# Masked queries from GpSimd to ScalarE, late gated products of the last group to VectorE, two sets of tiles for the third norm, and new orders on all five engines

## The chip, the cores and the metric

The kernel runs on one core of one Trainium2 chip. The metric is the device time of one execution in microseconds. Before the change three runs gave 496.95 us as the median, 493.89 us as the lowest and 501.56 us as the highest.

The core's engines run side by side, each through its own list of instructions in a fixed order: PE (TensorE, matrix products; PEld are its weight loads), DVE (VectorE), ACT (ScalarE), POOL (GpSimd), and SP, which issues most transfers. An engine whose next instruction must wait for a semaphore holds up everything behind it in its list.

## The reference, cut to what matters

The input `x` is 32 batches of 128 rows of 128 numbers, `ctx` has the same shape. Three sublayers follow each other, each as `x = layernorm(x + sublayer(x))`:

```
att   = softmax((x Wq^T)(x Wk^T)^T) / sqrt(128) @ (x Wv^T)                    # self attention, one head
x     = layernorm(x + att)
# eight heads of 16, q = x, k = v = ctx; ig, fg: gates from [q, k, v]
log_D = cumsum(log_sigmoid(fg))[s] - cumsum(...)[t] + ig[t]   (t <= s)
D     = exp(log_D - max_t log_D)
C     = (q_h k_h^T / 4) * D ;  h = C / (max(|sum C|, exp(-max)) + eps) @ v_h
x     = layernorm(x + layernorm_per_head(h) * out_w)
# mixture of 8 experts, the best 2 of each row by |x W_A[e]^T|
y_e   = (silu(x W_A[e]^T W_B[e]^T) * (x W_up[e]^T)) @ W_down[e]^T
x     = layernorm(x + sum over the two of w_e y_e)
```

## The kernel before, in words

The 32 batches are worked on in eight groups of four. Groups are gathered in units of 2, 3, 2 and 1 groups (`UNITS`). For units 0 to 2 the rows are routed: each row is scattered to the blocks of its two experts in device memory (indirect transfers by POOL, L751), the blocks are loaded back, put through their expert (`gu`, L1021, and `down`, L1036), stored, and gathered back (indirect transfers by POOL, L768), two gathers for each batch. Then DVE adds them to `x2` (`combine`, L1626 and L1629), and the third norm follows: statistics on DVE (`stats`, L1637 and L1644), four small operations on POOL (`rstd3`, L776, L678, L680, L780), four scalings on ACT (`finish`, L1217), and a store by SP. Unit 3, the last group, isn't routed: all eight experts run on all its rows (`all gate`, `all up`, `all down`; each in two halves f = 0 and 1), and weights that are zero for the experts not chosen do the rest.

In the second sublayer the scores of four heads at a time come from one product of 64 rows. For that, POOL multiplies the transposed rows `x1T` of a batch by a mask of heads into the tile `qmask` (128x512, L709), once for each of the 32 batches; `qmask` has two buffers, so batch i waits for the score products (`qk`, L942) of batch i-2. The decay matrix is built in the single bank `psM` (L923, L924), which ACT empties (`decay`, L1145); the same bank serves `x2T` and the routing scores (`hidsq`, L1182). DVE multiplies scores and decay (`cmat`, L1361). POOL also has the power functions of the head norm (`hrstd`, L718, then `hscale`, L725), whose result DVE waits for (`hn`, L1389).

For the last group, ACT takes the tanh of the gate product, DVE makes the silu (L1557), and the gated product of half 0 is one DVE operation that reads PSUM (L1565). That of half 1 goes another way: ACT copies the `up` product out of PSUM into the tile that the trace calls `cin` (L1232), and POOL multiplies (L787, written to `res` or `xin`).

The third norm has one set of small tiles, so its POOL part for group g waits until ACT has read those of group g-1 (`y_ready`, in `rstd`).

The order of the steps isn't computed while the kernel runs. Each engine has a string in `ORDER`; each letter stands for the next step of one lane of work (a: self attention of a group, k: masked queries, m: decay, q: scores, u: weighted values, n: head norm, h: routing scores, g and d: the two halves of an expert block, f: gathers, combines and the third norm of a unit, e and o: the last group's experts), and `walk` writes the steps out in that order. Waits inside the steps keep the data right; the strings alone decide who stands behind whom.

Of the kernel before, what the change touches and what calls it, by code (L numbers as in the profile page):

```python
# [5 lines left out]
ALU = mybir.AluOpType  # L6
# [25 lines left out]
    "T": "apaaaapppppapappjpppppppppajqajmaaamamujaumqamumumqumauajqaauauaqqmjmamjmuahumqhumuhaqmjhuamuaahuaum"  # L32
         "ajqmqamjumuauqhumqhmahjumuahmqajahuauaqjrmmmmuahuamuqhumqhmuhaamjhaauuaauqjmamamuxmugqjghmauhujmqdhg"
         "umuadghqxmjhuamuamqdmamuguadqguahudmqghamdghxjmdghdgmauhdgdgxujqrdgdgdgdguaxujqdmgmdgmdamgdagaaxuhgd"
         "guadmqdaghdumudhqjmuhaumxqjgguhdgjuqdgxmdgdgdmgmdgxumdgudhqgmduhgdmguhqxmdggdhdgmdghxudgdgurdgdgxqdg"
         "dgduudgxgddggdgdgxdhdgegdgdedexhggedgdgxedgdhdgehdggxedgdedghedgxgedodggedgdgxededgegdgodgxedgdgdedg"
         "eedoeeeoeeeoeeeoeeeeeoo",
    "A": "aaaaapappppppppppppajajmaamaaumuammumunmumauajauaunamamjammuhumhumunhamjhuamuaauhunmaamjamumuuhunmhm"
         "ahumjhuamjaahuunammmamuahuwmuhunmhmuhaamhjaauuaunjamammuxumgghmauhunmjhdumuagdhgxmjhuamunmadmmuguaau"
         "gdhuamdnghmdghxmdghdgmauhdgdgxudgdgdjgdguxunajwdmgmdgmdamgdagaxuagdhgudamdghdumundhmuhuamxgjgdguhunj"  # L40
         "dgxmdgdgdmgmdgxumdgudhgmdufhgdmgunhxmfdggdhdgmdghxudgdgudgdgxdgdgduwudngxgddggdgdgxdhdgegdgddexhgged"
         "gdgxedgdhdghdggxedgdedghedgxgdfdggedfgdgxededwgfgdgdgxedgdgdedgedeeeeeeeeeeefff",
    "V": "pvappppaiaiavjjjqaqvaqqanqqanjqqjnavqnqajnqaqqaqhnhjqjqnhanhqvaqnjqqnanqahqnjhqjhjqhrnrqnaqvnqaqwahn"
         "qqhaqwhnjqhjanvjaqqnanqaqgghjnqqjnqhhqgghjvnqqanqqnggaqnghaqhganhgghrggrggjqqwjgngjqgqwgngngaaggqqag"
         "hnqqahnhqqjfgjggnhgfqfgngqnggffgqqgffffhgfqgqhjngghgnghrggrggqqgwgwngggnggnggeggeehggggefghfgefhggff"
         "gefffghrggeffefggeffgfgfwewgoggoegegggeoeeeoefefofeefefoeefeffoffof",
# [41 lines left out]
def decoder_kernel(nc, x, ctx_in, wq, wk, wv, igate_w, igate_b, fgate_w, fgate_b, out_w,  # L88
# [45 lines left out]
    with ExitStack() as ctx:  # L134
# [209 lines left out]
        bn6c = sb("bn6c", [S, G, 6])  # L344
        mv3 = sb("mv3", [S, G, 2])
        var3 = sb("var3", [S, G])
        rstd3 = sb("rstd3", [S, G])
        negmean3 = sb("negmean3", [S, G])
        nmr3 = sb("nmr3", [S, G])

# [1320 lines left out]
```

## Time and profile before

| | us |
|---|---|
| three runs: median, lowest, highest | 496.95, 493.89, 501.56 |
| profiled execution, its own time | 495.58 |
| its span, first to last instruction | 493.8 |
| PE busy | 400.6 |
| DVE busy | 357.4 |
| POOL busy | 292.0 |
| ACT busy | 244.1 |
| mean granted TensorE clock | 0.926 of full |

Busy time is the time in which an engine has an instruction running. What it does not show is which of the engines the others wait for; that changes along the span. Until about 350 us attention, heads and expert blocks of several groups run interleaved; from 350 to 450 us mostly expert blocks of units 1 and 2; from 450 us on the gathers of unit 2, the last group's experts and the last three norms.

### The profile page before, as it was taken

To read this page: it belongs to the slowest core of one execution; us is meant where nothing else is said; L and a number is where in the kernel's file an instruction comes from. 1 tells how busy PE (TensorE), PEld (TensorE's weight loads), DVE (VectorE), ACT (ScalarE), POOL (GpSimd) and SP (SyncE) were. 2 spreads that over 40 slices of the span, in tenths; PEclk is the share of its full clock that TensorE was granted. 3 is DMA by queue.
4 is the path that set the end of the run, shared out by engine and by line. 5 is a ranking of instruction groups with operands and counts; after the bars stand their busy time and mean duration, and the time that the engine had idled before them with its cause. 6 is when DMAs were issued, how large, how long until landed. Compare 5 with 4: busy or idle time off the path is not lost. (4 is left out here: it accounts for less than half of the span.)

```text
span 493.8 us, 9063 instructions
## 1 busy us (share of the span) xinstructions
PE 400.6 (81%) x2682; PEld 281.7 (57%) x2706; DVE 357.4 (72%) x1076; ACT 244.1 (49%) x600; POOL 292.0 (59%) x319
## 2 busy tenths in 40 slices
PE   6858869887868879999869987998969889799840
PEld 4735435453434545567748655867857667586530
DVE  1744797798787887988897769988844478875860
ACT  2565464754644655665455635665523533653222
POOL 7241554566398863553588897744582477515771
PEclk9997997999878979999999997999987989899985
DMA  8980101001033012223544542756856757461111
GB/s 196 293 247 1 44 0 44 2 1 44 1 118 106 29 55 65 82 80 124 196 162 145 207 126 96 236 188 228 293 182 228 230 173 261 164 215 33 49 42 43
DMA packets 61361, 62.10 MB, mean 126 GB/s; under 512 B 6640, under 2 KB 49152, under 8 KB 61312
## 3 DMA queue, kind: packets, MB, share of 16 engines
q1 hardware_dynamic: 57728, 54.17, 33.0%
q0 software_dynamic: 3584, 7.35, 5.1%
q8 instruction: 22, 0.36, 0.3%
q14 instruction: 27, 0.22, 0.1%
HBM read 16.34 MB, written 14.88 MB: 63 GB/s over the span
## 5 line engine op out<-in xcount | busy, mean ns | idle before, releaser
L1021 PE MATMUL psG<-xsT,expert_w 128*128 128x128 f32 x616 | 85.9, 287 | 1.0 <-DMA expert_w<-wts 1.0
L1021 PEld LDWEIGHTS psG<-xsT,expert_w 128*128 128x128 f32 x616 | 79.7, 202 | 7.1 <-issue 4.0
L1036 PE MATMUL psT<-expert_w,hidden_rows 128*128 128x128 f32 x308 | 52.8, 296 | 16.4 <-DVE hidden_rows L1618 14.6
L1036 PEld LDWEIGHTS psT<-expert_w,hidden_rows 128*128 128x128 f32 x308 | 43.7, 200 | 38.5 <-DVE hidden_rows L1618 27.6
L709 POOL TENSOR_TENSOR qmask<-x1T,headmask 128x512 f32<-128x512 f32 x32 | 33.7, 1061 | 41.7 <-PE psB L942 29.4
L1145 ACT ACTIVATE decay<-psM 128x512 f32<-128x512 f32 x64 | 38.4, 600 | 36.0 <-PE psM L924 31.8
L718 POOL TENSOR_TENSOR hrstd<-hvar,minushalf 128x16 f32<-128x16 f32 x16 | 46.5, 2907 | 14.8 <-DVE hvar L1381 14.8
L924 PE MATMUL psM<-decay_x,decay_w 128*128 128x512 f32 x64 | 40.8, 638 | 15.0 <-issue 5.8
L1203 ACT ACTIVATE hidden_rows<-psG 128x256 f32<-128x256 f32 x77 | 29.5, 384 | 43.8 <-PE psG L1021 43.2
L1613 DVE SCALAR_TENSOR_TENSOR hidden_rows<-hidden_rows,psG 128x256 f32<-128x256 f32 x77 | 31.9, 414 | 17.6 <-ACT hidden_rows L1203 16.9
L1361 DVE SCALAR_TENSOR_TENSOR cmat<-psB,decay 128x512 f32<-128x512 f32 x52 | 34.5, 685 | 13.5 <-PE psB L942 7.4
L1210 ACT COPY chunk_rows<-psT 128x128 f32<-128x128 f32 x77 | 20.4, 265 | 31.8 <-PE psT L1036 30.9
L981 PE MATMUL psM<-aw,x2T 128*128 128x512 f32 x64 | 34.6, 622 | 1.2 <-ACT decay L1145 1.1
L751 POOL DMA_INDIRECT xs_d<-x,pos_lo x28 | 28.7, 1026 | 10.9 <-issue 6.3
L1618 DVE TENSOR_TENSOR hidden_rows<-hidden_rows,psG 128x256 f32<-128x256 f32 x77 | 32.4, 420 | 2.6
L768 POOL DMA_INDIRECT y_rows<-ys_d,pos_lo x28 | 27.5, 982 | 11.2 <-issue 7.1
L942 PE MATMUL psB<-qmask,cT 64*128 64x512 f32 x104 | 31.2, 678 | 1.3 <-ACT u_sb L1160 1.2
L751 POOL DMA_INDIRECT xs_d<-x,pos_hi x28 | 26.9, 959 | 8.5 <-issue 8.5
L768 POOL DMA_INDIRECT y_rows<-ys_d,pos_hi x28 | 26.8, 956 | 8.5 <-issue 8.5
L1182 ACT ACTIVATE hidsq<-psM 128x512 f32<-128x512 f32 x32 | 19.1, 596 | 19.4 <-PE psM L981 19.3
L1418 DVE TENSOR_REDUCE sc<-hidsq 128x8 f32<-128x512 f32 x32 | 21.7, 679 | 6.9 <-ACT hidsq L1182 6.6
L923 PEld LDWEIGHTS psM<-future,identb 128*128 128x128 bf16 x64 | 6.5, 101 | 31.5 <-issue 12.3
(272 smaller groups left out, 931.2 us busy)
## 6 DMA issues: line engine op xcount, KB each, us to landing
expert_w<-wts SPq DMA_DIRECT2D x77, 384.0 KB, 2.7
chunk_rows<-xs_d SPq DMA_DIRECT2D x17, 256.0 KB
ys_d<-chunk_rows SPq DMA_DIRECT2D x17, 256.0 KB
xs_d<-zeros SPq DMA_DIRECT2D x14, 256.0 KB, 3.9
xin<-in_x SPq DMA_DIRECT2D x8, 256.0 KB, 3.2
cin<-in_ctx SPq DMA_DIRECT2D x8, 256.0 KB, 3.5
out<-y_out SPq DMA_DIRECT2D x8, 256.0 KB, 2.5
chunk_rows<-in_L_ffn_W_down SPq DMA_DIRECT2D x1, 1024.0 KB, 6.9
```

Of the source, the lines that this page charges most:

```text
L709: pool.tensor_tensor(qmask[:, i % 2, :, :], x1T[g % 2][:, step[1], :].unsqueeze(1).to_broadcast([D, HG, S]), headmask[:].unsqueeze(2).to_b ...
L718: pool.tensor_tensor(hrstd[:, heads], hvar[:, heads], minushalf[:, 0:2 * H], ALU.pow)\
L751: pool.indirect_dma_start(xs_d[u % 2], bass.IndirectOffsetOnAxis(ap=pos[u % 2][:, k:k + 1], axis=0), x2[u % 3][:, k, :], None).then_inc(sc ...
L768: pool.indirect_dma_start(t[:, k, :], None, ys_d[u % 2][0:BLOCKS[u] * 128, :], bass.IndirectOffsetOnAxis(ap=pos[u % 2][:, k:k + 1], axis=0))\
L924: pe.matmul(psM[:], decay_w[p][:, k // 2, :], decay_x[p][:, h0:h0 + HG, :].rearrange("r h s -> r (h s)"), start=False, stop=True).then_inc ...
L981: pe.matmul(psM[:], x2T[:, i, :], aw[:], start=True, stop=True).then_inc(hid_ps.sem, 1)
L1021: ins = pe.matmul(psG[n % 2][:, c0:c0 + S], expert_w[n % AHEAD][:, s * F + f * 128:s * F + (f + 1) * 128], xsT[j % 2][:, i, :], start=True ...
L1036: ins = pe.matmul(psT[:, 0:128], hid[n % 2][:, f * S:(f + 1) * S], expert_w[n % AHEAD][:, 2 * F + f * D:2 * F + (f + 1) * D], start=(f == ...
L1145: act.activation(decay[i % 2][:].rearrange("t h s -> t (h s)"), psM[:], ACT.Exp, scale=-1.0)\
L1361: dve.scalar_tensor_tensor(out=cmat[i % 2][:].rearrange("t h s -> t (h s)"), in0=score_bank(i)[:], scalar=float(DH) ** -0.5, in1=decay[i % ...
L1613: dve.scalar_tensor_tensor(out=silu2[n % 2], in0=tanh[n % 2], scalar=1.0, in1=psG[n % 2][:, 0:F], op0=ALU.add, op1=ALU.mult).then_inc(silu ...
L1618: dve.tensor_tensor(hid[n % 2], silu2[n % 2], psG[n % 2][:, F:2 * F], ALU.mult)\
```

## The change: what it does

1. `qmask` moves from POOL to ACT. The one POOL product over 128x512 becomes four ACT operations over 128x128, each with one column of the mask as its scale. The waits are the same.
2. In the last group, half 1 of the gated product stays on ACT and POOL only for experts 0 to 2 (`SHARED = 3`). For experts 3 to 7 DVE does it straight from PSUM, as for half 0. PE's waits for the `up` bank follow.
3. The small tiles of the third norm exist twice, and the waits reach back two groups instead of one.
4. The five strings of `ORDER` are new.

```diff
-            "k": [(("qmask", i), "G") for i in range(G)],
+            "k": [(("qmask", i), "A") for i in range(G)],
...
-                    "e": [(("all " + part, e, f), "T" + ("A" if part == "gate" or f else "") +
-                           ("G" if part == "up" and f else "V")) for e in range(E) for f in range(FB)
+                    "e": [(("all " + part, e, f), "T" + ("AV" if part == "gate" else "AG" if f and e < SHARED else "V")) for e in range(E) for f in range(FB)
                           for part in ("gate", "up")],
...
-                    pool.tensor_tensor(qmask[:, i % 2, :, :], x1T[g % 2][:, step[1], :].unsqueeze(1).to_broadcast([D, HG, S]),
-                                       headmask[:].unsqueeze(2).to_broadcast([D, HG, S]),
-                                       ALU.mult).then_inc(qmask_out.sem, 1)
...
+                elif step[0] == "qmask":
+                    i = g * G + step[1]
+                    act.wait_ge(*x1T_sb(g))
+                    if i >= 2:
+                        act.wait_ge(*qk_ps(2 * (i - 2) + 1))
+                    if i == 0:
+                        act.wait_ge(const_ready, 1)
+                    for h in range(HG):
+                        ins = act.activation(qmask[:, i % 2, h, :], x1T[g % 2][:, step[1], :], ACT.Identity,
+                                             scale=headmask[:, h:h + 1])
+                    ins.then_inc(qmask_out.sem, 1)
...
-                    if g:
-                        pool.wait_ge(*nmr3_out(g - 1))
+                    b = g % 2
                     pool.wait_ge(*mv3_out(g))
-                    pool.tensor_tensor(negmean3[:], mv3[:, :, 0], minusone[:, 0:G], ALU.mult).then_inc(negmean3_out.sem, 1)
-                    rstd(g, mv3, var3, rstd3, mv3_out, var3_out, rstd3_out, y_ready)
+                    if g >= 2:
+                        pool.wait_ge(*nmr3_out(g - 2))
+                        pool.wait_ge(*y_ready(g - 2))
+                    pool.tensor_tensor(negmean3[b][:], mv3[b][:, :, 0], minusone[:, 0:G], ALU.mult).then_inc(negmean3_out.sem, 1)
+                    pool.tensor_tensor(var3[b][:], mv3[b][:, :, 1], epsilon[:, 0:G], ALU.add).then_inc(var3_out.sem, 1)
...
                     elif e:
-                        pe.wait_ge(*(all_up_out if f else all_hid0)(e - 1))
+                        pe.wait_ge(*(all_hid0 if f == 0 else all_up_out if e <= SHARED else all_hid1)(e - 1))
...
-                    dve.tensor_tensor(all_hid[e % 2][f], all_silu2[f], all_upper[f][:], ALU.mult).then_inc(all_hid0.sem, 1)
+                    dve.tensor_tensor(all_hid[e % 2][f], all_silu2[f], all_upper[f][:], ALU.mult)\
+                        .then_inc((all_hid1 if f else all_hid0).sem, 1)
```

Three places of the order follow. The first is POOL where unit 2's scatters end and unit 1's gathers begin (`xs_d<-x_2` is a scatter, `y_rows<-ys_d` a gather, `res<-probs,cin` a gated product of the last group). Before:

```order
L735 TENSOR_TENSOR rstd<-var,minushalf 128x4
L751 DMA xs_d<-x_2,pos_lo 3968x128
L751 DMA xs_d<-x_2,pos_hi 3968x128
L787 TENSOR_TENSOR res<-probs,cin 128x512
L768 DMA y_rows<-ys_d,pos_lo 128x128
L768 DMA y_rows<-ys_d,pos_hi 128x128
```

And with the change:

```order
L745 DMA xs_d<-x_2,pos_hi 3968x128
L712 TENSOR_TENSOR hrstd<-hvar,minushalf 128x16
L719 TENSOR_TENSOR hscale<-hrstd,outw_s 128x256
L727 TENSOR_TENSOR var<-mv,epsilon 128x4
L729 TENSOR_TENSOR rstd<-var,minushalf 128x4
L762 DMA y_rows<-ys_d,pos_lo 128x128
L762 DMA y_rows<-ys_d,pos_hi 128x128
L762 DMA y_rows<-ys_d,pos_lo 128x128
L762 DMA y_rows<-ys_d,pos_hi 128x128
L751 TENSOR_TENSOR score<-top,plushalf 128x8
```

The gated product no longer stands ahead of the gathers (it comes after nine of the twelve batches), the last power for the scores comes after two batches, and the last head norm of group 7 comes behind all sixteen scatters instead of behind ten of them.

The second place is POOL at its very end, where unit 2's gathers stand. Before, one of the pieces between two gated products and the start of the norms:

```order
L787 TENSOR_TENSOR res<-probs,cin 128x512
L768 DMA y_rows<-ys_d,pos_lo 128x128
L768 DMA y_rows<-ys_d,pos_hi 128x128
L787 TENSOR_TENSOR xin<-probs,cin 128x512
L776 TENSOR_TENSOR negmean<-mv,minusone 128x4
```

And with the change, the piece in which the gathers begin:

```order
L785 TENSOR_TENSOR res<-probs,cin 128x512
L772 TENSOR_TENSOR negmean<-mv,minusone 128x4
L773 TENSOR_TENSOR var<-mv,epsilon 128x4
L775 TENSOR_TENSOR rstd<-var,minushalf 128x4
L778 TENSOR_TENSOR nmr<-negmean,rstd 128x4
L762 DMA y_rows<-ys_d,pos_lo 128x128
L762 DMA y_rows<-ys_d,pos_hi 128x128
```

Before, five gated products stood with the sixteen gathers (one ahead of them, three between, one behind); now nothing stands between the sixteen, and the two norms of unit 2 follow them directly.

The third place is ACT in the first groups, where it empties the bank of the decay matrix. Before:

```order
L1145 ACTIVATE decay<-psM 128x512 x2
L1153 COPY uT<-psB 128x256
L1145 ACTIVATE decay<-psM 128x512
L1160 COPY u_sb<-psB 128x256
L1168 ACTIVATE sum_abs<-u_sb 128x16
L1171 ACTIVATE usq<-u_sb 128x256
L1145 ACTIVATE decay<-psM 128x512
```

And with the change:

```order
L1154 ACTIVATE decay<-psM 128x512
L1141 ACTIVATE qmask<-x1T,headmask 128x128 x4
L1154 ACTIVATE decay<-psM 128x512
L1162 COPY uT<-psB 128x256
L1154 ACTIVATE decay<-psM 128x512
L1169 COPY u_sb<-psB 128x256
L1177 ACTIVATE sum_abs<-u_sb 128x16
L1180 ACTIVATE usq<-u_sb 128x256
L1125 COPY x1T<-psA 128x512
L1141 ACTIVATE qmask<-x1T,headmask 128x128 x4
L1154 ACTIVATE decay<-psM 128x512
```

A masked query now stands between two reads of that bank. In the same list, the first scaling of unit 1's third norm (`y_out<-x_1`) moves from behind block 10 of unit 2 to behind block 13.

## Rows read from the trace of the kernel before

**Rows 1.** The page: span, then busy us (share of the span) and instructions.
```profile
span 493.8 us, 9063 instructions
PE 400.6 (81%) x2682; PEld 281.7 (57%) x2706; DVE 357.4 (72%) x1076; ACT 244.1 (49%) x600; POOL 292.0 (59%) x319
```

**Rows 2.** Windows: stretch, its us, busy PE, PEld, DVE, ACT, POOL, clock, DMA.
```profile
50.00:225.00 175.00, 144.70 (x971) 85.31 (x984) 143.21 (x412) 98.18 (x236) 105.94 (x94) 0.92 0.15 50
```

**Rows 3.** Timeline, end: start, us, engine, line, operation [idle before it <- releaser].
```profile
450.84 1.04 POOL L768 DMA_INDIRECT y_rows<-ys_d,pos_lo  x1 [4.13 <-DMA ys_d<-chunk_rows]
...
473.22 1.08 POOL L768 DMA_INDIRECT y_rows<-ys_d,pos_hi  x1 [0.30 <-issue]
474.32 1.27 POOL L787 TENSOR_TENSOR xin<-probs,cin 128x512 f32<-128x512 f32 x1
```

**Rows 4.** Timeline of DVE and PE in the last 45 us.
```profile
450.02 1.13 DVE L1574 SCALAR_TENSOR_TENSOR x<-psM,all_w,x 128x128 f32<-128x128 f32 x4 [1.77 <-PE psM L1064]
451.07 0.68 DVE L1565 TENSOR_TENSOR probsT<-v_sb,psB 128x512 f32<-128x512 f32 x1
451.66 0.68 DVE L1557 SCALAR_TENSOR_TENSOR probs<-zT,psA 128x512 f32<-128x512 f32 x1
...
476.62 0.35 DVE L1629 SCALAR_TENSOR_TENSOR x<-y_rows,w_lo,x 128x128 f32<-128x128 f32 x1
477.01 0.87 DVE L1637 BATCH_NORM_STATS2 bn6c<-x 128x6 f32<-128x128 f32 x4
...
452.40 1.95 PE L1064 MATMUL psM<-wts,xin 128*128 128x128 f32 x16
```

**Rows 5.** Timeline of POOL and ACT at the last two norms.
```profile
482.81 0.20 POOL L678 TENSOR_TENSOR var<-mv,epsilon 128x4 f32<-128x4 f32 x1 [1.48 <-ACT y_out L1217]
484.40 1.65 ACT L1217 ACTIVATE y_out<-x,nmr,rstd 128x128 f32<-128x128 f32 x4 [2.04 <-POOL nmr L780]
```

**Rows 6.** Timeline of several engines, 387 to 425 us, and one window there.
```profile
387.74 1.27 POOL L787 TENSOR_TENSOR res<-probs,cin 128x512 f32<-128x512 f32 x1 [13.49 <-ACT cin L1232]
395.34 0.35 DVE L1626 SCALAR_TENSOR_TENSOR x<-y_rows,w_hi,x 128x128 f32<-128x128 f32 x1 [3.04 <-DMA y_rows<-ys_d,pos_hi]
396.92 0.91 PE L1036 MATMUL psT<-expert_w,hidden_rows 128*128 128x128 f32 x4 [3.19 <-DVE hidden_rows L1618]
...
397.60:401.00 3.40, 3.40 (x13) 2.52 (x12) 1.44 (x4) 0.65 (x2) 2.49 (x4) 0.54 0.46 159
...
421.07 1.65 ACT L1217 ACTIVATE y_out<-x,nmr,rstd 128x128 f32<-128x128 f32 x4 [4.85 <-POOL nmr L780]
...
424.11 0.79 PE L1036 MATMUL psT<-expert_w,hidden_rows 128*128 128x128 f32 x4 [3.31 <-DVE hidden_rows L1618]
```

**Rows 7.** Groups of instructions: busy us, mean ns of one | idle before.
```profile
L709 POOL TENSOR_TENSOR qmask<-x1T,headmask 128x512 f32<-128x512 f32 x32 | 33.7, 1061 | 41.7 <-PE psB L942 29.4 <-ACT x1T L1127 12.2
L1109 ACT ACTIVATE probs<-psA,negmax 128x128 f32<-128x128 f32 x32 | 11.3, 371 | 4.9 <-DVE negmax L1271 4.9
```

**Rows 8.** Waits of PEld, 50 to 225 us: us in total, times, longest.
```profile
PEld psM L923 <- ACT hidsq L1182: 9.1, 7, 3.0
PEld psG L952 <- DVE cmat L1361: 7.5, 5, 2.6
PEld psM L923 <- ACT decay L1145: 6.2, 7, 1.4
PEld psB L952 <- DVE cmat L1361: 5.4, 6, 2.2
```

**Rows 9.** Timeline of POOL and DVE where a DVE operation runs long.
```profile
59.24 1.19 POOL L709 TENSOR_TENSOR qmask<-x1T,headmask 128x512 f32<-128x512 f32 x1 [0.17 <-ACT x1T L1127]
59.56 1.15 DVE L1393 TENSOR_TENSOR res<-hn,x 128x256 f32<-128x256 f32 x1
...
324.93 1.16 DVE L1629 SCALAR_TENSOR_TENSOR x<-y_rows,w_lo,x 128x128 f32<-128x128 f32 x1
```

**Rows 10.** Waits over the whole span, one line.
```profile
DVE hn L1389 <- POOL hscale L725: 9.7, 7, 2.8
```

More of the change, by code:

```diff
@@ L31 @@
 ORDER = {
[L32 to L46, printed above, removed]
-    "G": "vcccavkkkjkankkvjknknaknkjvnkknankkkjvwnksnssssanskksvsjknnkaknjkvnknknakwkssssjsnsnsksssksvsanfkkff"
-         "fjknfnffffkfnwsssssnssnsefffffffffffffewfefefefffefffefefff",
@@ L49 @@
-    "S": "lcllllbbbblxxxlbbxbbybbxbbybbxbbybbbbybbbbybbbyxxxbbxbbybbxbbybfbxbfbybbxbbybbxbbybbbbybbbbyxxbbbyxb"
-         "bxbbybbxbbybbxbbfybfbbbyfbbbyyfff",
+    "T": "apaaaappppaapppppppjpappjpppqajaaamamjamuaumqmumuaqmjaumuaqaauauqqjmjmmumauaqhumuhqmahjmuahumqaahumu"
+         "amqamjmjuauaquhumqhmahuajmuahamqaahujuaqjarmmmmuuqhumuahqjmahamauhuamqahujaumammjmuuqxguauhqmjhgmdgh"
+         "udmgahuxmqdhumugmqdmgmujduaqguahudmqxhamghadmgahdgmahdgdgxjuuqrdgajdgdgudgxajuaqdgdgaadgadgxadgamgmg"
+         "mdjmuduhqmduhudmqhamujhumqxgghjudgudgxmqdmdgmgmdugudgxhqdmghdumghudmgdgxqdghdgmdghdgxudguqrdgdgdgxdg"
+         "dgduduxggddggdgdxgdgdghddhghedhxegghdgdgxedgdegdeedgxgdedgegdedgxedgodggodgdgxeedggdedgdoxgdgdgdedge"
+         "edeoeeeeeoeeeeoeeeeeoeo",
@@ new lines @@
+    "A": "aaaaaappppppppapkpkjpkppajaamaamamuumkmumunakmaumujkaauaunkkjmmamumauhumunhmakhkmujhuamkaahumunmkamj"
+         "amuauuhunmhmakkhuamujhaamkahuaujnakmmmmuuhumunahkkwmahjmuaahumkaahujaunmmmmuukxguauhnkmhgmjdhgmudgah"
+         "uxmkdhumungmkdmgmujduakguahudnmxhmghaamdgahdgmhdgdgxuudgakkdgjdgduwgxajunakdgdgadgaadgxadgmgmgmdmudu"
+         "hkmduhudnmhakmuhujxmgkghjudgundgxmkdmdgmgmdugudgxhkdmghdumghudnfgdgxdmfghdgmdghdgxudgudgdgdwgxdgdgdu"
+         "dunxggddggdgdxgdgdghddhghedhxgghdgdgxedgdwegdedgxgdedggddgxeedgdggdgdfxgefdgegdedgfdxgdgdgddgedeeeee"
+         "eeefff",
@@ new lines @@
+    "V": "pvapppapiaiavjjjaqaqvaqqanqqjnqqjnaqqnqaqjnavqanqhhjqnjhqhvqnaqjnqqananqahqnhjqjhqahrnarnqqanqqjavqw"
+         "nhjhqnjqhaqwahjvnqaqnqqangnqjhgqnjhghqqghvnqgqgnqqjngnqhaqnhgaghgahrgarggqjqwgjggnjwggagagngaqqgngqq"
+         "aqnqhhjnqjqgghhfgngfqfgqngfnggqqfgfhffghfjfggqqnghgnghrggrggwwgqqggngggggngngghghehegghrggfwgwefgfee"
+         "ggfffgfgfgeefgfoefggfofgfgefggegogggegeeeoeeeefeofeefeefofefeefeeoefffof",
+    "G": "vcccavjanvjnnanjvnnanjvwnsnsassnssjsvsnannjvnnnawsssssssnjssnssasnvffjffnfnfffffnwssssssssnnffwfffff"
+         "ffefeffffeffffffffffff",
@@ L51 @@
+    "S": "lcllllbbbbllxxxbbxbbybbxbbybbxbbybbbbybbbbybbbyxxxbbxbbybbxbbybbfxbfbybbxbbybbxbbybbbbybbxxbbybbbyxb"
+         "bxbbybbxbbybbxbbybbfbfbybbfbyyfff",
 }
@@ L113, in decoder_kernel @@
     AHEAD = 4
+    SHARED = 3
     BLOCKS = [(2 * n * N + E * 127) // 128 for n in UNITS[:LAST]] + [0]
@@ L343, in decoder_kernel @@
         all_w = sb("all_w", [S, G, E])
[L344 to L349, printed above, removed]
+        bn6c = [sb(f"bn6c{i}", [S, G, 6]) for i in range(2)]
+        mv3 = [sb(f"mv3{i}", [S, G, 2]) for i in range(2)]
+        var3 = [sb(f"var3{i}", [S, G]) for i in range(2)]
+        rstd3 = [sb(f"rstd3{i}", [S, G]) for i in range(2)]
+        negmean3 = [sb(f"negmean3{i}", [S, G]) for i in range(2)]
+        nmr3 = [sb(f"nmr3{i}", [S, G]) for i in range(2)]
         qkv_loaded = sem("qkv_loaded")
@@ L1217, in c @@
                         ins = act.activation(y_out[g % 2][:, i, :], x2[u % 3][:, group_first(g) + i, :], ACT.Identity,
-                                             bias=nmr3[:, i:i + 1], scale=rstd3[:, i:i + 1])
+                                             bias=nmr3[g % 2][:, i:i + 1], scale=rstd3[g % 2][:, i:i + 1])
                     ins.then_inc(y_ready.sem, 1)
```

23 lines of the change are left out of this document (10 added, 13 removed).

## The prediction

> **What bounds the kernel now.** I read the page first: no engine is full. PE is busy for 81% of the span, DVE for 72%, POOL for 59%, ACT for 49% [rows 1]. So the end is set by chains that pass from engine to engine, and I looked at three stretches apart. From 50 to 225 us, where the masked queries are made, PE is busy for 144.7 of 175 us and DVE for 143.2, ACT for 98.2, POOL for 105.9 [rows 2]. What PE's weight loads wait for there stands in the waits [rows 8]: ACT, which must empty the bank of the decay matrix (9.1 + 6.2 = 15.3 us in 14 waits), and DVE's scores (7.5 + 5.4 = 12.9 us). None of the named waits is for a masked query; in the groups of instructions it is POOL that sits idle before them, 41.7 us, mostly for PE [rows 7]. Between 387 and 425 us PE stands still twice for over 3 us [rows 6], and in the last 44 us the timeline of POOL is one chain of gathers and gated products from 450.84 to 475.6 us [rows 3], then three norms one after the other [rows 5].
>
> **The end: gated products off POOL.** The gathers can't start before the last store of expert rows has landed (450.84 us, behind a wait for it) [rows 3]. Sixteen of them follow; each takes 0.94 to 1.08 us and 0.30 us of issue, so 1.25 us. Before, three products of 1.27 us (1.43 us with their gaps) stood between them, and the last gather ended at 474.3 us; one more product followed [rows 3]. With nothing between, sixteen take 16 x 1.25 = 20 us and end at 470.8 us. The last pair of combines ran 1.9 us and more after its gather before (474.3 to 476.2, start of the pair that ends with the row at 476.62) [rows 3, 4], so now it starts at 472.8 us. Behind it DVE has, by its new order: the pair (2 x 0.39, from the pace 476.62 to 477.01), statistics (0.87 and 0.38 for their two parts), the last down (1.05, from the pace 450.02 to 451.07) and statistics again [rows 4]: 472.8 + 0.8 + 1.25 + 1.05 + 1.3 = 477.2 us. POOL's norm takes 1.6 us (482.81 to 484.40) and ACT's four scalings 1.65 us [rows 5]. Before, POOL's second small operation waited 1.48 us for ACT's read of the one set of tiles [rows 5]; with two sets that wait is gone, so the last scaling ends at 477.2 + 0.1 + 1.6 + 1.65 = 480.6 instead of 484.40 + 1.65 = 486.05 us: **-5.5 us**. What comes after it (493.8 - 486.05 = 7.7 us) stays.
>
> Does DVE keep up? It has, behind the last expert block, nine silus and nine gated products at a pace of 0.6 us (451.07 to 451.66), five downs at 1.05, eight pairs at 0.8 and three statistics at 1.25 [rows 4]: 10.8 + 5.3 + 6.4 + 3.8 = 26.3 us, from about 447.5 to 473.8 us if it never waited, against 477.2 us in the chain above. It is covered, with only 3 us to spare. Against that, PE's new order has one down more and two gate or up products less ahead of unit 2's last block; a down is 16 products in 1.95 us [rows 4], the two are worth about half of it: **+1 us**.
>
> **From 350 to 450 us: who stands behind whom.** Before, POOL sat idle for 13.49 us with a gated product at its head, which waited for ACT's copy, and unit 1's gathers stood behind it, from 389 us on. DVE's first combine was then late by 3.04 us, the expert rows queued behind it too, and PE lost 3.19 us, after which its granted clock was 0.54, near 1.2 instead of 2.4 GHz, for 3.4 us of work: another 3.4 x 0.46 = 1.6 us [rows 6]. The new order puts the gathers first. At 421.07 us ACT waited 4.85 us for POOL's norm, behind the same gathers, with its copies of expert rows queued behind that, and PE lost 3.31 us [rows 6]; I add 1.6 us of slow clock as at the first. The scaling now stands three blocks later. That is 9.7 us for the two. I don't take it all: POOL now meets the power for the scores after four gathers, and that needs the last routing scores, and the head norm of group 7 now waits for six more scatters, so that DVE may be late there. I take **-7 us**; ends 0 (each stall comes back at another place) and -9.7.
>
> **The masked queries.** POOL loses 33.7 us [rows 7]. ACT has not run this form. Four scalings with two per-partition operands took 1.65 us [rows 5], the upper bound. An operation of the same size with one such operand took 371 ns (probs) [rows 7]; four of them, overlapped like the scalings, are 1.2 us, and this is nearest. ACT so gets 32 x 1.2 = 38 us (53 at the upper bound), and loses five copies. Most of it falls in ACT's idle time, but not all: PE waited 15.3 us for ACT while ACT worked 98.2 us, 0.156 us for each us of work [rows 2, 8]; 38 x 0.156 = **+6.0 us**. Ends: 0, if every masked query falls in a gap, and +38, if each stands in full ahead of a read that PE waits for.
>
> The Trainium skill, "ScalarE: Activation LUTs", section "Rules for kernel authors", says that a multiplication belongs on VectorE, not on ScalarE, which speaks against this change; its section "What ACT_TABLE_LOAD costs" makes an operation with one pointer operand 280 ns + 0.833 ns for each element, which for four, overlapped, gives an estimate of 1.26 us. The trace agrees with the duration (371 ns), and the sum would come out the same; whether VectorE would have been the better place no row shows.
>
> On the other side, DVE runs better without POOL's reads. While POOL made a masked query (59.24 to 60.43 us) DVE's addition of two tiles of SBUF took 1.15 us and ended just behind it; at 324.93 us one took 1.16 us whose like takes 0.35 [rows 9, 4]. I count 18 such cases beside masked queries, from the one at 59.56 to the one at 324.93 us, 14.7 us over the shortest of each kind. PE waits 12.9 / 143.2 = 0.09 us for each us of DVE's work [rows 2, 8], so 14.7 us are worth **-1.3 us** of path; ends 0 and -14.7. Then DVE waited 9.7 us for POOL's head norm [rows 10]; masked queries were about a fifth of POOL's work in the stretch, so **-2 us**.
>
> The Trainium skill, "SBUF — State Buffer", section "Who interferes with whom", gives the rule: a VectorE instruction with two inputs in SBUF and a GpSimd instruction that reads SBUF exclude each other, and ScalarE waits for nobody. By it all 14.7 us of DVE time come back and ACT pays none of them; the trace agrees at 59.56 us.
>
> **The sum.** Against the profiled execution's own time, 495.6 us: -5.5 + 1.0 - 7.0 + 6.0 - 1.3 - 2.0 = -8.8, so **486.8 us**, 487. That execution was 1.4 us under the median of the runs shown (496.95).
>
> **Rivals.**
> - *A, the forecast*, 487 us, anywhere from 481 to 494. Chance 0.44.
> - *B, ScalarE becomes what PE waits for* (slower). The new order has a masked query between two reads of the decay bank, and behind the score products of two batches before. The other terms are worth 14.8 us together, so the kernel is slower than before from 14.8 / 32 = 0.46 us of path for each masked query, and slower by over 2% from (14.8 + 11.3) / 32 = 0.82 us. For it: PE waits for ACT more than for any other engine in that stretch, and an in-order engine holds up all that is behind. Against: ACT is idle for 44% of it. At 0.75 us each: 495.6 - 14.8 + 24 = 505 us. Chance 0.17. The rule of the Trainium skill on multiplications ("ScalarE: Activation LUTs", "Rules for kernel authors") would bring it about in this way.
> - *C, VectorE's relief reaches PE.* DVE is as full as PE from 50 to 225 us [rows 2]. If half to all of the 14.7 us count instead of 1.3: 481 to 473, named 477. Against: PE's waits for DVE are only 12.9 us. Chance 0.18.
> - *D, the end doesn't shorten.* Five products more on DVE, 3 us of slack, waits for gathers in its order: DVE ends where POOL did, or a new stall takes the place of the two. 487 + 5.5 = 492 us. Chance 0.21.
>
> **The numbers.** Predicted is A's 487 us. Two per cent, about what a measurement of this kernel can tell from no change, is 487.0 and 506.9 us around the median. Faster by over that: half of A, and C: 0.42. Slower: most of B above 0.8 us, and a little for what I haven't seen: 0.11. Within: 0.47. The range is 475 to 502 us: it leaves out the lower part of C and the upper part of B, under 0.2 together.
>
> **What would show it.** Right: POOL's sixteen last gathers run without a gap, the last scaling ends about 30 us after their first one starts (480.6 - 450.84), where it was 35 us before; no wait of over 3 us of ACT for POOL's norm before 440 us; a masked query takes 1.2 us on ACT; DVE's sum of two tiles is near 0.42 us; PE's waits for ACT from 50 to 225 us are about 20 us. Wrong: those waits are over 30 us (B), PE's idle time from 50 to 225 us falls from 30.3 to under 25 us (C), or DVE runs without gaps from 447 us to its last statistics (D). The forecast fails as a whole if a wait that I didn't look for, in orders that are new on every engine, is worth more than 10 us.

## The result, and the profile after

Three runs of the changed kernel took 480.51 us in the median (478.51 to 480.88), against 496.95 before; the ratio of the runs is 0.969, 95% interval 0.959 to 0.978. It is faster, at a point inside the predicted range (475 to 502) and 6.5 us under the predicted 487. The profiled execution took 480.88 us, 14.7 us less than the 495.58 of before, where the sum had said 8.8 less. Some executions of every kernel run at a lower mean clock and take a few per cent longer; the ratios here and below leave them out, the medians below include them.

The page's first part: the span, then for each engine busy us (share of the span) and instructions; it answers to [rows 1].

```profile
span 479.1 us, 9164 instructions
PE 395.8 (83%) x2706; PEld 275.5 (58%) x2706; DVE 335.9 (70%) x1081; ACT 276.7 (58%) x723; POOL 253.1 (53%) x282
```

POOL lost 39 us of work and ACT won 33, as the diff says. DVE lost 21.5 us, though the change gave it five gated products more: its operations became shorter. PE did the same work and is busy for 4.8 us less, and its mean granted clock rose from 0.926 to 0.951.

**The end** came as the sum had it. The timeline of POOL and ACT from the first of unit 2's gathers to the last scaling (start, us, engine, line, operation, idle time before it and its releaser) answers to [rows 3, 5]:

```profile
441.86 1.04 POOL L762 DMA_INDIRECT y_rows<-ys_d,pos_lo  x1 [14.17 <-DMA ys_d<-chunk_rows]
443.21 0.95 POOL L762 DMA_INDIRECT y_rows<-ys_d,pos_hi  x1 [0.30 <-issue]
...
460.90 0.94 POOL L762 DMA_INDIRECT y_rows<-ys_d,pos_hi  x1 [0.30 <-issue]
...
467.96 0.20 POOL L772 TENSOR_TENSOR negmean<-mv,minusone 128x4 f32<-128x4 f32 x1 [0.62 <-DVE mv L1654]
469.71 1.65 ACT L1226 ACTIVATE y_out<-x,nmr,rstd 128x128 f32<-128x128 f32 x4 [0.69 <-POOL nmr L778]
```

Sixteen gathers with nothing but 0.30 us of issue between them took 20.0 us (20 predicted), the last norm no longer waits for ACT's read of the one set, and the last scaling ends at 471.36, 29.5 us after the first gather starts. Before it was 35.2 us, the prediction had 29.8. DVE does not run without gaps up to its last statistics: it waits 0.50 us for a gather at 463.49.

**Where the rest was won** is another matter. Landmarks of the two traces, in us:

| | before | after | difference |
|---|---|---|---|
| unit 0's first scatter | 143.54 | 139.77 | -3.8 |
| unit 1's first scatter | 246.30 | 241.73 | -4.6 |
| unit 2's first scatter | 349.11 | 342.31 | -6.8 |
| unit 2's first gather | 450.84 | 441.86 | -9.0 |
| last scaling ends | 486.05 | 471.36 | -14.7 |

Up to 349 us, where my terms for PE's stalls hadn't begun and those for masked queries summed to +2.7 us, the kernel was 6.8 us ahead. Between unit 2's first scatter and its first gather, where I had put -7 (+1 for PE's order), it won 2.2 us: 99.6 us against 101.7. Of the two large stalls of [rows 6] the first is down to 1.73 us, and the second has left its place, with one of 2.32 us earlier. The largest is now another one. First POOL and DVE, then PE, with the two smaller ones at the end:

```profile
361.37 0.95 POOL L745 DMA_INDIRECT xs_d<-x,pos_hi  x1 [0.30 <-issue]
362.35 2.94 POOL L712 TENSOR_TENSOR hrstd<-hvar,minushalf 128x16 f32<-128x16 f32 x1
366.02 0.43 DVE L1398 TENSOR_TENSOR hn<-u_sb,hscale 128x256 f32<-128x256 f32 x1 [4.37 <-POOL hscale L719]
368.52 1.22 PE L1034 MATMUL psT<-expert_w,hidden_rows 128*128 128x128 f32 x4 [4.55 <-DVE hidden_rows L1628]
369.54 1.70 PE L1019 MATMUL psG<-xsT,expert_w 128*128 128x128 f32 x7
...
398.07 0.71 PE L1034 MATMUL psT<-expert_w,hidden_rows 128*128 128x128 f32 x4 [1.73 <-DVE hidden_rows L1628]
...
412.82 0.71 PE L1034 MATMUL psT<-expert_w,hidden_rows 128*128 128x128 f32 x4 [2.32 <-DVE hidden_rows L1628]
```

Group 7's second head norm stands behind all sixteen scatters. DVE waits 4.37 us for it, with an expert's product queued behind, and PE waits 4.55 us for that product. The products that follow run at half speed (1.22 us where the same four mostly take 0.61 to 0.71).

This stall isn't new. The kernel before had it too, ahead of the stretch from 387 to 425 us in which the prediction looked for stalls. The same three operations there:

```profile
361.59 2.94 POOL L718 TENSOR_TENSOR hrstd<-hvar,minushalf 128x16 f32<-128x16 f32 x1
365.25 0.43 DVE L1389 TENSOR_TENSOR hn<-u_sb,hscale 128x256 f32<-128x256 f32 x1 [2.79 <-POOL hscale L725]
367.76 1.22 PE L1036 MATMUL psT<-expert_w,hidden_rows 128*128 128x128 f32 x4 [3.64 <-DVE hidden_rows L1618]
```

So the change made PE's wait there 0.9 us longer. Two views of the whole stretch, from unit 2's first scatter to its first gather, tell what the 2.2 us are: PE's waits for DVE's expert rows (total, times, longest), and the window (its us, busy PE, PEld, DVE, ACT, POOL, granted clock, DMA share, GB/s). Before, and then with the change:

```profile
PE psT L1036 <- DVE hidden_rows L1618: 11.3, 6, 3.6
349.11:450.84 101.73, 88.96 (x568) 71.64 (x568) 64.91 (x196) 43.24 (x116) 55.02 (x61) 0.92 0.60 204
```

```profile
PE psT L1034 <- DVE hidden_rows L1628: 10.7, 7, 4.6
342.31:441.86 99.55, 85.69 (x593) 70.22 (x592) 66.68 (x199) 43.22 (x117) 53.46 (x60) 0.97 0.64 216
```

PE's waits for those rows fell by 0.6 us only, and its idle time rose from 12.8 to 13.9 us. What was won is that its products took 3.3 us less (more of them, x593 against x568, as the stretches differ a little), at a higher granted clock.

**The masked queries** cost ACT what was expected: 40.4 us in 128 operations of 390 ns (38 predicted). Below stand that group, and then waits of PE's weight loads and of DVE from 50 to 225 us (total, times, longest), which answer to [rows 7, 8]:

```profile
L1141 ACT ACTIVATE qmask<-x1T,headmask 128x128 f32<-128x128 f32 x128 | 40.4, 390 | 10.4 <-PE psB L940 8.2 <-PE psG L940 2.1
...
PEld psM L921 <- ACT decay L1154: 8.3, 9, 1.4
PEld psG L950 <- DVE cmat L1370: 5.7, 3, 2.1
PEld psM L921 <- ACT hidsq L1191: 5.8, 8, 1.5
PEld psB L950 <- DVE cmat L1370: 4.7, 5, 1.7
...
DVE cmat L1370 <- ACT decay L1154: 12.3, 9, 3.0
```

And one row of the same view of the kernel before:

```profile
DVE cmat L1361 <- ACT decay L1145: 1.9, 2, 1.2
```

PE's weight loads wait 14.1 us for ACT's decay and hidden squares where it was 15.3, so by the sign that I had named ScalarE's masked queries cost nothing. But that sign looks at one reader only: DVE's scores wait 12.3 us for ACT's decay, and before that was 1.9 us. Not all of it is due to the masked queries: in the new order without them (e9 below) it is 6.1 us. PE waits for DVE in turn.

### The profile page after: what moved, and what is told of

Its sections match the earlier page's. It is cut to its first block and busy times, and to the rows that moved or that the text cites. A ratio compares the mean times of both kernels' runs of the same rounds, so it can differ in the third digit from the quotient of the medians.

```text
span 479.1 us, 9164 instructions
## 1 busy us (share of the span) xinstructions
PE 395.8 (83%) x2706; PEld 275.5 (58%) x2706; DVE 335.9 (70%) x1081; ACT 276.7 (58%) x723; POOL 253.1 (53%) x282
## 5 line engine op out<-in xcount | busy, mean ns | idle before, releaser
L1019 PE MATMUL psG<-xsT,expert_w 128*128 128x128 f32 x616 | 82.7, 280 | 3.5 <-ACT xsT L1205 2.0
L1019 PEld LDWEIGHTS psG<-xsT,expert_w 128*128 128x128 f32 x616 | 77.3, 196 | 8.4 <-ACT xsT L1205 3.2
L712 POOL TENSOR_TENSOR hrstd<-hvar,minushalf 128x16 f32<-128x16 f32 x16 | 46.6, 2914 | 29.8 <-DVE hvar L1390 29.5
L1141 ACT ACTIVATE qmask<-x1T,headmask 128x128 f32<-128x128 f32 x128 | 40.4, 390 | 10.4 <-PE psB L940 8.2
L762 POOL DMA_INDIRECT y_rows<-ys_d,pos_lo x28 | 27.4, 980 | 34.5 <-DMA ys_d<-chunk_rows 27.5
L922 PE MATMUL psM<-decay_x,decay_w 128*128 128x512 f32 x64 | 39.5, 617 | 0.0
L921 PE MATMUL psM<-future,identb 128*128 128x512 bf16 x64 | 25.8, 402 | 10.6 <-ACT decay L1154 5.1
L1427 DVE TENSOR_REDUCE sc<-hidsq 128x8 f32<-128x512 f32 x32 | 21.5, 678 | 11.6 <-ACT hidsq L1191 11.4
```

The lines of the kernel that those rows point to most:

```text
L712: pool.tensor_tensor(hrstd[:, heads], hvar[:, heads], minushalf[:, 0:2 * H], ALU.pow)\
L762: pool.indirect_dma_start(t[:, k, :], None, ys_d[u % 2][0:BLOCKS[u] * 128, :], bass.IndirectOffsetOnAxis(ap=pos[u % 2][:, k:k + 1], axis=0))\
L922: pe.matmul(psM[:], decay_w[p][:, k // 2, :], decay_x[p][:, h0:h0 + HG, :].rearrange("r h s -> r (h s)"), start=False, stop=True).then_inc ...
L1019: ins = pe.matmul(psG[n % 2][:, c0:c0 + S], expert_w[n % AHEAD][:, s * F + f * 128:s * F + (f + 1) * 128], xsT[j % 2][:, i, :], start=True ...
L1141: ins = act.activation(qmask[:, i % 2, h, :], x1T[g % 2][:, step[1], :], ACT.Identity, scale=headmask[:, h:h + 1])
```

## Experiments

All times are medians; ratios are against the kernel before, run on the same chip. Not all kernels ran on one chip: the kernel before took 494.6 to 497.3 us in the median on the four that were used, and the changed kernel's 480.5 us is of three executions. So a difference of two medians from different chips is uncertain by 2 to 3 us, and the ratios are given beside the main ones. Theory 1: relief of GpSimd and VectorE gained the first 345 us. Theory 2: the new order did.

**e1: the end alone, in the old order** (no masked query moved).

```diff
+    SHARED = 3
...
-        mv3 = sb("mv3", [S, G, 2])
+        mv3 = [sb(f"mv3{i}", [S, G, 2]) for i in range(2)]
```

> Order and masked queries of the kernel before; only the gated products of experts 3 to 7 go to VectorE and the third norm has two sets of tiles. By my sum this is the end alone: -5.5 us, some 491 us beside 496.5, with the last scaling about 30 us after the first of the last gathers. Rival: with the old order the five products hold VectorE up and the end shortens by less than 2 us, 495 or more.

Measured 491.75 us against 497.32; ratio 0.988 (0.983 to 0.992): -5.6 us. In its trace the last scaling ends 30.6 us after the first of the last gathers, where it was 35.2; so 4.7 us are won in the end itself, and another 2.4 us ahead of it (that gather starts at 448.43 us). The end's term holds in the median, and without the new order.

**e2: the masked queries alone, in the old order.**

```diff
-            "k": [(("qmask", i), "G") for i in range(G)],
+            "k": [(("qmask", i), "A") for i in range(G)],
```

> Order of the kernel before; only the masked queries go to ScalarE, put into its order at the times at which GpSimd made them. Theory 1 (the relief of GpSimd and VectorE is what the first 345 us gained): 5 to 7 us faster, 490 us, and routing of unit 2 ends near 339 instead of 345 us. Theory 2 (the new order gained it): no change or slower by the +2.7 of my terms, 496 to 500 us.

Measured 490.1 us against 497.32; ratio 0.982 (0.976 to 0.988): -7.2 us. Theory 1's size in time. Its profiled execution took 495.33 us, 5 us above this median, so its landmarks are not used.

**e3: all three edits in the old order.**

The five strings are those of the kernel before, without the ten steps of the five later products on ACT and POOL, with five on DVE (the last line of its string is shown), and with the 32 masked queries in ACT's string instead of POOL's.

```diff
-         "gefffghrggeffefggeffgfgfwewgoggoegegggeoeeeoefefofeefefoeefeffoffof",
+         "gefffghrggeffefggeffgfgfwewgoggoegeggegeoeeeeoefeefofeefefoeeefeeffoffof",
```

> All three edits in the order of the kernel before: what is left to the changed kernel is the new order. Theory 1: 484 to 486 us, with only some 4 us left to the order. Theory 2: 491 to 494 us, so the order is worth 10 us or more. The stalls at 387 to 425 us should be there again in both.

Measured 484.47 us; ratio 0.969 (0.961 to 0.976). e1 and e2 add up (-5.6 - 7.2 = -12.8; measured -12.9). To the changed kernel's 480.5 us some 4 us are left, and the two ratios are the same, so with the masked queries on ACT the order's share is 0 to 4 us. Of the stalls that were expected again, one is there (PE waits 4.21 us at 417.62 us) and the other is 1.67 us (at 389.19); in e1 they are 4.23 and 1.68 us. So the first was halved by the edits of the end, without the new order.

**e4: the changed kernel with the head norm of group 7 earlier.** Only POOL's string: the norm goes behind the fifth of eight batches of scatters.

```diff
-    "G": "vcccavjanvjnnanjvnnanjvwnsnsassnssjsvsnannjvnnnawsssssssnjssnssasnvffjffnfnfffffnwssssssssnnffwfffff"
+    "G": "vcccavjanvjnnanjvnnanjvwnsnsassnssjsvsnannjvnnnawsssssssnjssnssasnvffjffnfnfffffnwsssssnssnsffwfffff"
```

> The changed kernel with two steps of GpSimd moved: group 7's second head norm ahead of the last scatters, so that it doesn't stand behind all sixteen. If the wait of 4.5 us of TensorE at 364 to 368 us is a real loss: 3 to 5 us faster, 476 to 478 us, and x2T of the last group at 367 instead of 371 us. Rival: the last unit's gathers wait for the last expert rows all the same and those are bound elsewhere: 480 us, the gain given back by 442 us.

Measured 479.7 us; ratio 0.964 (0.959 to 0.969): not told apart from the changed kernel. The wait for the norm is gone, and the rival is right. Rows of POOL, SP's queue and PE in e4:

```profile
353.10 2.94 POOL L712 TENSOR_TENSOR hrstd<-hvar,minushalf 128x16 f32<-128x16 f32 x1
364.65 0.96 POOL L745 DMA_INDIRECT xs_d<-x,pos_hi  x1 [0.30 <-issue]
...
366.89 0.92 SPq L579 DMA_DIRECT2D chunk_rows<-xs_d  x2
368.51 1.70 SPq L590 DMA_DIRECT2D expert_w<-wts  x2
...
371.60 1.15 PE L1019 MATMUL psG<-xsT,expert_w 128*128 128x128 f32 x8 [3.72 <-DMA expert_w<-wts]
```

The norm and the operations that follow it take POOL some 5 us in the middle of the scatters (2.94 us for the row shown), and these now end at 365.6 instead of 362.3. SP's load of the scattered rows waits for them, the next expert's weights stand behind that load in SP's queue, and PE now waits 3.72 us for those weights, a few us behind the stall that was removed. From unit 2's first scatter to its first gather it is again 99.6 us. In all fourteen kernels of this study that stretch took 98.9 to 101.7 us, whatever stalls it held. What sets the 100 us as a whole was not taken apart.

**e5: the changed kernel with its masked queries back on POOL,** in the new order.

```diff
-            "k": [(("qmask", i), "A") for i in range(G)],
+            "k": [(("qmask", i), "G") for i in range(G)],
```

> The changed kernel, its order too, with the masked queries back on GpSimd at the times at which ScalarE made them. Theory 1 (relief of GpSimd and VectorE): 6 to 8 us slower than the changed kernel, 487 to 488 us, routing of unit 2 near 345 us. Theory 2 (the order): within 2 us of it, 479 to 482 us. By my own terms (-6.0 +1.3 +2.0) it would be 478 us.

Measured 483.75 us; ratio 0.977 (0.972 to 0.982): 3.2 us slower than the changed kernel, between the theories, in intervals that overlap a little. Against e1, which differs by the order alone, it is 8.0 us faster (4.4 us in the profiled executions). By the ratios it is 5.1 us. So the order is worth 4 to 8 us with the masked queries on POOL. Both theories hold in part: unit 2's first scatter starts at 348.1 us in e1, 345.7 in e5, 343.3 in e3 and 342.3 in the changed kernel, so the masked queries' move brings it forward by 3.4 to 4.8 us and the order by 1.0 to 2.4.

**e6: POOL's load put back, with nobody waiting for it.**

```diff
+                elif step[0] == "dummy":
...
+                    pool.tensor_tensor(zeros[:], zeros[:], headmask[:].unsqueeze(2).to_broadcast([D, HG, S]),
+                                       ALU.mult).then_inc(dummy_out.sem, 1)
```

> The changed kernel, and beside it GpSimd makes 32 products of the size of a masked query, of a tile of zeros, at the times of the masked queries; nobody waits for them. It puts the load back on GpSimd and its reads beside VectorE without the dependence. If contention and GpSimd's queue are the gain: 4 to 7 us slower than the changed kernel, 485 to 487 us, and VectorE's busy time 10 to 15 us up. If what counted was that masked queries came late from GpSimd: under 2 us slower.

Measured 488.15 us; ratio 0.987 (0.981 to 0.993), 7.6 us slower than the changed kernel and with no overlap of the intervals. The 32 products took POOL 33.4 us (1042 ns each, 1061 for a masked query). In the rows of e6, one of them and the DVE operation beside it, and the group of that operation; then the same group in the changed kernel and in the kernel before:

```profile
58.24 1.04 POOL L714 TENSOR_TENSOR zeros<-zeros,headmask 128x512 f32<-128x512 f32 x1
58.31 1.24 DVE L1408 TENSOR_TENSOR hn<-u_sb,hscale 128x256 f32<-128x256 f32 x1 [1.15 <-POOL hscale L729]
...
L1408 DVE TENSOR_TENSOR hn<-u_sb,hscale 128x256 f32<-128x256 f32 x16 | 11.8, 736 | 7.9 <-POOL hscale L729 7.8
```

```profile
57.28 0.43 DVE L1398 TENSOR_TENSOR hn<-u_sb,hscale 128x256 f32<-128x256 f32 x1 [1.54 <-POOL hscale L719]
L1398 DVE TENSOR_TENSOR hn<-u_sb,hscale 128x256 f32<-128x256 f32 x16 | 8.0, 502 | 7.5 <-POOL hscale L719 7.5
```

```profile
L1389 DVE TENSOR_TENSOR hn<-u_sb,hscale 128x256 f32<-128x256 f32 x16 | 11.9, 746 | 9.8 <-POOL hscale L725 9.7
```

The sum of all DVE operations over the shortest of their kind, where one of the 32 products ran beside them, is 13 to 15 us in some 20 cases, by where such a case is taken to begin (15 to 19 us before), and DVE's busy time is up by 12.7 us (348.6 against 335.9). 7.6 us of path for 12.7 us of DVE's time is 0.6 us for each us. In part it may also be POOL's own queue, which the 33 us hold up; this run does not separate the two.

**e7: masked queries made twice on ACT.**

```diff
+                    for h in range(HG):
+                        ins = act.activation(qmask[:, i % 2, h, :], x1T[g % 2][:, step[1], :], ACT.Identity,
+                                             scale=headmask[:, h:h + 1])
+                    ins.then_inc(qmask_once.sem, 1)
+                    act.wait_ge(*qmask_once(i))
```

> The changed kernel with every masked query made twice on ScalarE, one after the other: 32 times 1.3 us more of ScalarE. By my term of 0.156 of path for each us of ScalarE's work: +6.5 us, 487 us. If masked queries fall in its gaps: under +2 us, 482. If they stand in full ahead of reads that TensorE waits for: over +20 us.

Measured 518.81 us; ratio 1.045 (1.039 to 1.052): +38.3 us for 32 more, 1.2 us each. Here the others wait for ScalarE: rival B of the prediction exists, above the load that the change put there. The waits from 50 to 225 us of e7 (total, times, longest) show a part of the 38 us:

```profile
DVE cmat L1375 <- ACT decay L1159: 18.3, 9, 5.3
DVE sc L1432 <- ACT hidsq L1196: 16.2, 6, 6.2
...
PEld psM L921 <- ACT decay L1159: 12.2, 11, 2.5
PEld psM L921 <- ACT hidsq L1196: 8.9, 6, 3.0
```

DVE's two waits for ACT are 34.5 us (18.8 in the changed kernel), PE's 21.1 (14.1).

**e8: a masked query as one ACT operation.**

```diff
-                    for h in range(HG):
-                        ins = act.activation(qmask[:, i % 2, h, :], x1T[g % 2][:, step[1], :], ACT.Identity,
-                                             scale=headmask[:, h:h + 1])
+                    ins = act.activation(qmask[:, i % 2, :, :], x1T[g % 2][:, step[1], :].unsqueeze(1).to_broadcast([D, HG, S]),
+                                         ACT.Identity, scale=headmask[:, 0:1])
```

> The changed kernel with a masked query as one operation of 128x512 and one column of the mask for all heads, instead of four of 128x128 (so three of four heads are masked wrongly). It saves ScalarE some 0.6 us each, 20 us in all. By my term: -3 us, 477 us. If they fall in gaps: no change, 480 us.

Measured 469.86 us; ratio 0.949 (0.944 to 0.953): -10.7 us for 18 us less of ACT's work. The group of instructions in e8:

```profile
L1140 ACT ACTIVATE qmask<-x1T,headmask 128x512 f32<-128x512 f32 x32 | 22.8, 720 | 9.5 <-PE psB L940 8.2 <-PE psG L940 1.1
```

**e9: no masked query but the first two.**

```diff
+                    if i < 2:
...
-                    pe.wait_ge(*qmask_out(g * G + b))
+                    pe.wait_ge(*qmask_out(min(g * G + b, 1)))
```

> The changed kernel with only the first two masked queries made, on ScalarE; all later score products read those two again (the masked queries of the other 30 batches are left out). It gives the gross price of a masked query on ScalarE (this against the changed kernel, 480.5 us) and on GpSimd (against 483.75 us, the changed kernel with them on GpSimd). By my term of 6.0 on ScalarE: 474.5 us. If ScalarE's price is that of the one-operation form, 0.5 us for each us of its work: 460 us, and GpSimd's price is then over 20 us, not the 3.3 of my sum.

Measured 470.76 us; ratio 0.952 (0.946 to 0.958). This is the run that sizes both terms. On ACT the masked queries cost 480.5 - 470.8 = 9.7 us, on POOL 483.75 - 470.8 = 13.0 us (8.5 and 12.7 by the ratios). The 13.0 us are all that they cost there: DVE's longer operations, POOL's queue, and score products that wait for them. And e8 lies at e9's time, with intervals that nearly coincide: 22.8 us of ScalarE's work in pieces of 0.72 us cost nothing that can be told.

Where the 9.7 us are, a place shows in which the order has two masked queries in a row. ACT and PE of the changed kernel from 64 us, then ACT and PE of e9 at the same steps:

```profile
65.75 2.45 ACT L1141 ACTIVATE qmask<-x1T,headmask 128x128 f32<-128x128 f32 x8 [0.81 <-PE psB L940]
68.21 1.28 ACT L1148 ACT_TABLE_LOAD   x1
69.50 0.20 ACT L1148 ACTIVATE expm<-psT 128x32 f32<-128x32 f32 x1
...
69.84 1.77 PE L890 MATMUL psT<-cT,gate_p 128*64 128x128 f32 x8 [2.20 <-ACT expm L1148]
71.59 0.99 PE L922 MATMUL psM<-decay_x,decay_w 128*128 128x512 f32 x1
```

```profile
62.61 1.28 ACT L1149 ACT_TABLE_LOAD   x1
64.53 0.20 ACT L1149 ACTIVATE expm<-psT 128x32 f32<-128x32 f32 x1 [0.63 <-PE psT L899]
...
65.99 1.09 PE L890 MATMUL psT<-cT,gate_p 128*64 128x128 f32 x8
67.05 0.58 PE L922 MATMUL psM<-decay_x,decay_w 128*128 128x512 f32 x1
```

With the masked queries, ACT's table load and its exponential come behind 2.45 us in one piece; PE stands for 2.20 us, and the products behind take longer (1.77 for 1.09, 0.99 for 0.58 us). In e9 the table load ran while PE made the scores. Windows of both (stretch, its us, busy PE, PEld, DVE, ACT, POOL, then the granted clock), first the changed kernel, then e9:

```profile
60.00:70.00 10.00, 5.97 (x46) 3.44 (x45) 6.40 (x17) 7.57 (x21) 6.38 (x5) 1.00 0.00 1
70.00:80.00 10.00, 8.76 (x49) 5.27 (x48) 6.44 (x21) 4.49 (x15) 1.76 (x3) 0.66 0.01 2
```

```profile
60.00:70.00 10.00, 7.28 (x62) 3.85 (x62) 8.14 (x17) 6.18 (x18) 7.15 (x5) 1.00 0.00 1
70.00:80.00 10.00, 8.57 (x56) 4.69 (x56) 9.28 (x38) 5.04 (x13) 2.64 (x5) 1.00 0.19 55
```

**e10: every other masked query on POOL.**

```diff
+            "k": [(("qmask", i), "A") for i in range(0, G, 2)],
+            "z": [(("qmask", i), "G") for i in range(1, G, 2)],
```

> The changed kernel with masked queries of odd batches on GpSimd and of even batches on ScalarE, at the times at which ScalarE made them. If each engine's price grows with its own load (ScalarE 0.5 for each us, GpSimd small at half the load): 474 to 477 us. If GpSimd's price is the contention with VectorE for each query: about the mean of the two, 482 us.

Measured 481.2 us; ratio 0.972 (0.967 to 0.976): near the mean of the two, no gain. DVE's time over the shortest beside a masked query of POOL is 7.6 us, where it was 14 to 19 in e5, by the same count as in e6.

**e11: the masked queries on VectorE.**

```diff
+                    dve.tensor_tensor(qmask[:, i % 2, :, :], x1T[g % 2][:, step[1], :].unsqueeze(1).to_broadcast([D, HG, S]),
+                                       headmask[:].unsqueeze(2).to_broadcast([D, HG, S]),
+                                       ALU.mult).then_inc(qmask_out.sem, 1)
```

> The changed kernel with all masked queries on VectorE, one product of 128x512 each, at the times at which ScalarE made them. The Trainium skill, ScalarE: Activation LUTs, Rules for kernel authors, puts a multiplication on VectorE: by it this is faster than the changed kernel. By rows: 32 times 0.69 us is 22 us on an engine that was busy 128 of 175 us; at VectorE's 0.09 of path for each us +2 against -6 on ScalarE, 476 us. If VectorE's work is on the path as ScalarE's is (0.5): +11 against -20, 471 us. If VectorE becomes the bound, over 485 us.

Measured 483.91 us; ratio 0.973 (0.968 to 0.979). The group of instructions in e11:

```profile
L1360 DVE TENSOR_TENSOR qmask<-x1T,headmask 128x512 f32<-128x512 f32 x32 | 23.4, 741 | 1.6 <-ACT x1T L1125 1.6
```

23.4 us of VectorE's work against e9 cost 13.1 us: 0.56 us of path for each us, close to e6's 0.6. The rule of the Trainium skill ("ScalarE: Activation LUTs", "Rules for kernel authors") that a multiplication belongs on VectorE holds for the engine's time (741 ns against four times 390, 1.26 us overlapped) and isn't borne out for the kernel's: in the place tried here it is 3.4 us slower in the median, with intervals that overlap.

**e12: each masked query made by two engines at once, with e4's order.**

```diff
-                    for h in range(HG):
+                    for h in range(2):
...
+                    pool.tensor_tensor(qmask[:, i % 2, 2:HG, :], x1T[g % 2][:, step[1], :].unsqueeze(1).to_broadcast([D, 2, S]),
+                                       headmask[:, 2:HG].unsqueeze(2).to_broadcast([D, 2, S]),
```

> The changed kernel with the earlier head norm of e4 and each masked query made by two engines at once: two heads on ScalarE, two on GpSimd (one product of 128x256). It has the same loads on the two engines as e10, but each masked query is ready after about 0.65 us and not 1.26. If the load of each engine alone sets the price, it is as e10, 480 to 481 us. If the time that a masked query holds its engine up in one piece is what counts (one operation of 0.72 us cost nothing in e8): 474 to 477 us, faster than both the changed kernel and e4. If waiting for two engines costs more than it saves: over 483 us.

Measured 477.35 us (473.36 to 479.16); ratio 0.963 (0.957 to 0.968). It has the lowest median of the kernels that leave nothing out, 3.2 us under the changed kernel and 2.4 under e4. The intervals overlap with both, so it is the best found and not shown to be faster than they are. Against e10, with nearly the same work for the two engines, it is 3.9 us faster, of which e4's norm is worth up to 0.8; that points to the length of one piece more than to the sum of work, without proving it.

## Why the prediction was right or wrong

- **The time.** Range and sign were right. But 487 us lay at the very edge of two per cent, and I gave "within" (0.47) more than "faster" (0.42); measured was 3.1%. (Half of A and C are 0.40 together, not the 0.42 that I wrote.)
- **The end (-5.5): right.** 29.5 us from first gather to last scaling (29.8 predicted, 35.2 before), and -5.6 us by e1, of which 4.7 in the end itself.
- **The order (-7 for two stalls, +1): right in sum, wrong in place, and a step that failed.** Runs give the order 0 to 4 us with masked queries on ACT and 4 to 8 without. But not between unit 2's first scatter and first gather, where 2.2 us were won. What fails is the step that counts a removed stall at its full length. Two waits of 6.5 us together were to go, and PE's waits for expert rows fell from 11.3 to 10.7 us. Waits of 1.73 and 2.32 us are left near the two, the first of them shorter in the old order too (e1). And I had named the head norm of group 7 only as what might be late next and kept 2.7 us for it, where it already cost PE 3.64 us; it now costs 4.55. Of the slow clock behind the stalls (3.2 us in the term) about as much was won, 3.3 us of PE's busy time. In e4 the norm's stall was removed too, and PE waited for weights instead, 3.72 us: that stall had another one under it.
- **The masked queries on ScalarE (+6.0): within its bounds, sized low.** 9.7 us by e9. The price is not a share of ScalarE's work. 22.8 us cost nothing (e8), 40.4 us cost 9.7, and twice as much costs 48 (e7). A masked query cost 0.32 us in the mean (e9 still makes two), under rival B's break-even of 0.46, and a second one beside it 1.2, far above.
- **The relief of VectorE and GpSimd (-1.3 and -2.0): the step that failed.** It was worth 13.0 us (e5 against e9). The contention itself was read rightly: the 15 us of long DVE operations went, and came back with e6's products. What was wrong is the price of 0.09 us of path for each us, PE's own waits for DVE over DVE's work. Runs give 0.6 (e6, with POOL's queue in it) and 0.56 (e11). DVE is busy for 15.0 us more in e5 than in e9 (352.6 against 337.6); at 0.56 that is 8.4 of the 13.0 us, an estimate. The other 4.6 us, POOL's queue and masked queries that come late, no run takes apart; the prediction had -2.0 for them. A likely reason for the higher price is that PE's waits leave out what DVE delays through ACT and POOL, which wait for DVE and are waited for in turn; no run tests that by itself. By the Trainium skill ("SBUF — State Buffer", "Who interferes with whom") such a DVE operation and POOL's read exclude each other, and ACT never waits; the rows of e6 agree with the first half, and ACT's 390 ns in every kernel with the second. So rival C's mechanism came about, with half or more of the 14.7 us, and only the higher price on ScalarE kept the time out of its lower half: 480.5 is at C's upper end, outside A's 481 to 494 by a hair. That it isn't further from 487 is luck: the relief was worth 9.7 us more than its terms and ScalarE's work cost 3.7 us more, and the two misses partly cancel.
- **The sum.** The masked queries were to cost 2.7 us and gained 3.2 in the new order, by medians (4.2 by the ratios of e5 and the changed kernel, whose intervals overlap; in the old order the sign is clear, -7.2 us in e2). The other two parts were -5.5 and -6, measured -5.6 and -8 (median) or -4.4 (profile). By the ratios, which add up, the three are -6.2 (the end), -5.1 (the order) and -4.2 (the masked queries), 15.5 us in all. So the miss of 5.9 us in the profiled execution (14.7 - 8.8) is about what the masked queries were mis-sized by.
- **The signs that I named.** PE's waits for ACT from 50 to 225 us were to be near 20 us for A and were 14.1: a miss, and it pointed at a cost of nothing. PE's idle time of 28.1 us there (175 - 146.93; C's mark was under 25) spoke against C. Both misled. The first does not see waits through DVE. The second counts slow products as busy.
